# One block of eight of the first relational sum made on chip, and the edge-feature stage placed inside the norm after it

## What was changed

In the first relational sum, from set 28 on and for 17 quads, GpSimd gathers seven blocks of eight. The eighth block of each of a quad's four sets is made on chip: 25 picks take its source rows from H as columns, VectorE multiplies them by eight masks of the edge type, TensorE multiplies each part by its relation's matrix and sums the eight in PSUM, and the messages are copied out, transposed and copied into the ring. The plan of the pairs that runs beside this sum moves to earlier sets and other buffers. The edge-feature stage becomes part of the norm: VectorE adds only the second relational sum to X there, the bias having been added to X inside the second sum, and TensorE, ScalarE and GpSimd do the edge products beside the norm. The weights of the queries move from the norm to the beginning of the second relational sum.

```diff
         def stage_sum(name, table, bias, aside, plan):
 
-            RG, RM, GROUPS_N = 16, 4, -(-ST // 4)
+            RG, RM, NS, GROUPS_N, Q0, QUADS = 16, 4, 8, -(-ST // 4), 7, ST // 16
+            COUNT = QUADS - Q0
...
+            def gathers(g):
+
+                return 7 if 4 * Q0 <= g < 4 * QUADS else min(8, 2 * ST - 8 * g)
+
+            def chunks(s):
+
+                q, v = (s + 1) // 4 + 1 - Q0, (s + 1) % 4
+                return [(q, c) for c in range(*((0, 8), (8, 16), (16, NT), (0, 0))[v])] if 0 <= q < COUNT else []
+
+            def ends(s, v):
+
+                q = s // 4 + 1 - Q0
+                return s % 4 == v and 0 <= q < COUNT
...
+                    sp.dma_start(WR, rel_w[0]).then_inc(s_wr, 16)
+                    for q in range(COUNT):
+                        if q >= 2:
+                            sp.wait_ge(sel_act, NA * (q - 1))
+                            sp.wait_ge(sel_dve, ND * (q - 1))
+                            sp.wait_ge(part_done, q - 1)
+                        for dst, rows in ((SRC, "src"), (TYP, "etype")):
+                            rows = t[rows][0:16 * QUADS].rearrange("(q u v) e -> q u v e", u=4, v=4)
+                            sp.dma_start(dst[q % 2].rearrange("p (u e) -> p u e", u=4),
+                                         rows[Q0 + q, :, 3, P:2 * P].unsqueeze(0).to_broadcast([P, 4, P])
+                                         ).then_inc(s_src[q % 2], 16)
...
+                    def distance(j):
+
+                        q, c = j // NA, ACT_TILES[j % NA]
+                        if j % NA == 0:
...
+                        nc.scalar.activation(DIST[j % 2], SRC[q % 2], ACT.Abs, bias=away[:, c:c + 1]
+                                             ).then_inc(dist_done, 1)
...
+                    def select(j):
+
+                        i = NT * (j // NA) + ACT_TILES[j % NA]
+                        act.wait_ge(dist_done, j + 1)
+                        if i >= NS:
+                            act.wait_ge(pick_done, i - NS + 1)
+                        nc.scalar.activation(SEL[i % NS], DIST[j % 2], ACT.Relu, bias=ones[:, 0:1], scale=-1.0
+                                             ).then_inc(sel_act, 1)
+
+                    def messages_out(q):
+
+                        act.wait_ge(message_done, q + 1)
+                        nc.scalar.copy(TURN, BANK).then_inc(out_done, 1)
+
+                    def messages_in(q):
+
+                        act.wait_ge(turn_done, q + 1)
+                        g = 4 * (Q0 + q)
+                        act.wait_ge(sum_done, g + 3 - RG + 7)
+                        o = (g % RG) * 1024
+                        nc.scalar.copy(G[:, o:o + 4096].rearrange("p (g k) -> p g k", g=4)[:, :, 7 * D:8 * D], v3(BANK)
+                                       ).then_inc(made, 1)
...
-                        for c in range(8 * g, min(8 * g + 8, 2 * ST)):
+                        for c in range(8 * g, 8 * g + gathers(g)):
...
+                    def select(q, c):
+
+                        i = NT * q + c
+                        if c == DVE_TILES[0]:
+                            dve.wait_ge(s_src[q % 2], 32 * (q // 2 + 1))
+                        if i >= NS:
+                            dve.wait_ge(pick_done, i - NS + 1)
+                        dve.tensor_scalar(SEL[i % NS], SRC[q % 2], node[:, c:c + 1], None, ALU.is_equal
+                                          ).then_inc(sel_dve, 1)
+
+                    def relation_parts(q):
+
+                        dve.wait_ge(s_src[q % 2], 32 * (q // 2 + 1))
+                        dve.wait_ge(pick_done, NT * (q + 1))
+                        for r in range(R_REL):
+                            ins = dve.scalar_tensor_tensor(PART[r], TYP[q % 2], float(r), BANK, ALU.is_equal, ALU.mult)
+                        ins.then_inc(part_done, 1)
+
                     for s in range(SETS):
                         if s in parts:
                             parts[s]()
+                        for q, c in chunks(s):
+                            if c in DVE_TILES:
+                                select(q, c)
                         m = M[s % RM]
                         if s >= RM:
                             dve.wait_ge(sum_done, s - RM + 1)
@@ -1189,10 +1318,42 @@
                             ins = dve.tensor_scalar(m[:, k * P:(k + 1) * P], iota_row[:], drel[:, c:c + 1],
                                                     wgt[:, c:c + 1], ALU.is_equal, ALU.mult)
                         ins.then_inc(m_done, 1)
+                        if ends(s, 2):
+                            relation_parts(s // 4 + 1 - Q0)
...
+                    def pick(q, c):
+
+                        i = NT * q + c
+                        if c in DVE_TILES:
+                            pe.wait_ge(sel_dve, ND * q + DVE_TILES.index(c) + 1)
+                        else:
+                            pe.wait_ge(sel_act, NA * q + ACT_TILES.index(c) + 1)
+                        if c == 0 and q:
+                            pe.wait_ge(made, q)
+                        nc.tensor.matmul(BANK, H[:, c * D:(c + 1) * D], SEL[i % NS], start=(c == 0),
+                                         stop=(c == NT - 1)).then_inc(pick_done, 1)
+
+                    def messages(q):
+
+                        if q == 0:
+                            pe.wait_ge(s_wr, 16)
+                        pe.wait_ge(part_done, q + 1)
+                        for r in range(R_REL):
+                            ins = nc.tensor.matmul(BANK, WR[:, r * D:(r + 1) * D], PART[r], start=(r == 0),
+                                                   stop=(r == R_REL - 1))
+                        ins.then_inc(message_done, 1)
+
+                    def turn(q):
+
+                        pe.wait_ge(out_done, q + 1)
+                        for u in range(4):
+                            ins = nc.tensor.transpose(BANK[:, u * P:(u + 1) * P], TURN[:, u * P:(u + 1) * P], ident[:])
+                        ins.then_inc(turn_done, 1)
+
                     pe.wait_ge(s_first, 16)
                     for b in range(7):
                         nc.tensor.matmul(PS[:, b * 512:(b + 1) * 512], ident[:], first, start=True, stop=True)
@@ -1200,11 +1361,15 @@
                     for s in range(SETS):
                         if s in parts:
                             parts[s]()
+                        if ends(s, 3):
+                            turn(s // 4 + 1 - Q0)
                         tiles = load_tiles(mybir.EngineType.PE, ntile, s * 4, NT - 1)
                         at = load_tiles(mybir.EngineType.PE, pos, s * 4, 4 * RG - 1)
                         pe.wait_ge(m_done, s + 1)
                         if s < GROUPS_N:
-                            pe.wait_ge(full[s % RG], 128 * (s // RG) + 16 * min(8, 2 * ST - 8 * s))
+                            if s % 4 == 0 and 0 <= s // 4 - Q0 < COUNT:
+                                pe.wait_ge(made, s // 4 - Q0 + 1)
+                            pe.wait_ge(full[s % RG], 16 * sum(gathers(g) for g in range(s % RG, s + 1, RG)))
                         for u, (n, e) in enumerate(zip(tiles, at)):
                             acc = PS[:, bass.ds(n * D, D)]
                             for g in range(2):
@@ -1213,6 +1378,10 @@
                                                        G[:, bass.ds(e * (2 * D) + g * D, D)],
                                                        start=False, stop=True, skip_group_check=True)
                         ins.then_inc(sum_done, 1)
+                        if ends(s, 2):
+                            messages(s // 4 + 1 - Q0)
+                        for q, c in chunks(s):
+                            pick(q, c)
...
```

```diff
+                            beside.gpsimd(pool)
                         then.gpsimd(pool)
+                        if beside:
+                            beside.gpsimd_last(pool)
 
                 @block.vector
                 def _(dve):
                     ch = Chain(name + "_c", dve)
+                    if beside:
+                        beside.vector(dve)
                     ch(dve.tensor_reduce(mu, v3(X[:]), AX_X, ALU.add))
                     ch(dve.tensor_scalar(mu, mu, 1.0 / D, None, ALU.mult))
...
                         nc.scalar.activation(sq[:, a * D:b * D], H[:, a * D:b * D], ACT.Square).then_inc(s_sq, 1)
                     act.wait_ge(s_var, 1)
                     nc.scalar.activation(std, var, ACT.Sqrt).then_inc(s_std, 1)
+                    if beside:
+                        beside.scalar_out(act, sq)
...
-                            then.tensor_first(pe)
-                        transpose_tiles(pe, H, s_h, s_t)
+                        if beside:
+                            beside.tensor(pe)
+                        transpose_tiles(pe, H, s_h, s_t, beside.s_out if beside else None)
                         if then:
                             then.tensor(pe, s_te)
 
-        def transpose_tiles(pe, src, s_in, s_out):
```

(60 more changed lines are left out.)

## The computation

```
h = relu(layernorm(x))
x = x + gat(h, src, dst)                         # first layer
h = relu(layernorm(x))
H = einsum('ni,rio->nro', h, einsum('rb,bio->rio', comp1, V1))
m = H[src, etypes] * edge_weight[:, None]        # one message per edge
h1 = relu(segment_sum(m, dst, 3125) + bias1)     # first relational sum
x = x + relational_conv(h1, comp2, V2, bias2)    # same form, second sum
h = relu(layernorm(x))                           # norm n2
x = x + transformer_conv(h, src, dst)
h = relu(layernorm(x))
e = relu(bn(edge_attr @ w1 + b1)) @ w2 + b2      # edge features
agg_edge = segment_sum(e, dst, 3125)             # added to h
x = x + mlp(h + agg_edge + segment_sum((h + agg_edge)[src], dst, 3125))
```

## The kernel as it stood

| | |
|---|---|
| time, median of 3 | 5568.07 us (5562.93 to 5568.13) |
| profiled execution | 5566.18 us, span 5564.5 us |
| PE busy | 3871.1 us, 70% |
| DVE busy | 2740.8 us, 49% |
| ACT busy | 2314.2 us, 42% |
| POOL busy | 3839.8 us, 69% |
| gathers of the first relational sum (L1171, 782) | 761.4 us busy |
| its sums (L1212, 1664 records) | 359.4 us busy |
| picks of the last sum (L1358, 1200 records) | 542.5 us busy |
| mean granted TensorE clock | 0.807 |

### Its profile

One profiled execution on the slowest core, in us unless ns is written; L12 is line 12 of the kernel. 1 busy time (PEld: TensorE's weight loads), 2 busy tenths in 40 slices (PEclk: granted clock), 3 DMA queues, 4 the chain that ended last, 5 costly groups with the idle time before them and its releaser, 6 DMA issues. The chain is left out here.

```text
span 5564.5 us, 77284 instructions
## 1 busy us (share of the span) xinstructions
PE 3871.1 (70%) x20656; PEld 3102.3 (56%) x20656; DVE 2740.8 (49%) x9085; ACT 2314.2 (42%) x4851; POOL 3839.8 (69%) x3983
## 2 busy tenths in 40 slices
PE   3888888755333333777877776666766676988885
PEld 2666666634333333577777764655665663555554
DVE  4677777752232222434444455777777764332222
ACT  3665565210000000333333335556665636866662
POOL 6777777517777777477777755777777725777774
PEclk7888888677556556877787778999999988999997
DMA  5444434332222211422222216555555512222221
GB/s 132 115 116 115 115 115 113 100 133 79 52 54 52 53 52 52 142 60 60 60 60 60 60 54 184 159 158 159 159 160 159 159 29 73 60 60 60 60 58 41
DMA packets 404081, 521.01 MB, mean 94 GB/s; under 512 B 102664, under 2 KB 288436, under 8 KB 403276
## 3 DMA queue, kind: packets, MB, share of 16 engines
q0 software_dynamic: 126592, 262.15, 18.8%
q1 hardware_dynamic: 274380, 253.55, 15.2%
q10 hardware_dynamic: 2689, 0.36, 0.1%
HBM read 469.67 MB, written 46.01 MB: 93 GB/s over the span
## 5 line engine op out<-in xcount | busy, mean ns | idle before, releaser
L1861 POOL DMA_INDIRECT arena<-tab_x,idx_a x880 | 831.4, 945 | 313.6 <-issue 267.0
L1171 POOL DMA_INDIRECT arena<-tab_rel,idx_b x782 | 761.4, 974 | 393.0 <-issue 238.0
L770 POOL DMA_INDIRECT arena<-tab,idx_a x784 | 776.6, 991 | 244.8 <-issue 237.7
L529 POOL DMA_INDIRECT arena<-tab_rel,idx_b x782 | 742.8, 950 | 268.0 <-issue 230.7
L1267 POOL DMA_INDIRECT arena<-tab_h,idx_a x686 | 659.2, 961 | 268.5 <-issue 208.8
L1212 PE MATMUL PS<-arena,att 128*128 x1664 | 359.4, 405 | 594.7 <-DMA arena<-tab_rel,idx_b 578.9
L1212 PEld LDWEIGHTS PS<-arena,att 128*128 128x128 f32 x1664 | 335.9, 309 | 619.3 <-issue 619.3
L1189 DVE TENSOR_SCALAR att<-iota_row,drel,wgt 128x128 f32<-128x128 f32 x832 | 223.3, 369 | 693.2 <-PE PS L1212 693.2
L1358 PE MATMUL PS<-arena,H 128*128 128x512 f32 x1200 | 542.5, 606 | 11.7 <-ACT arena L1304 11.7
L628 DVE TENSOR_TENSOR arena<-arena,PS 128x128 f32 x832 | 240.9, 290 | 569.4 <-PE PS L591 482.6
L587 PE MATMUL PS<-arena,att 128*128 x1664 | 365.3, 359 | 205.1 <-POOLq L535 168.8
(11 more groups left out here) (404 smaller groups left out, 8306.8 us busy)
## 6 DMA issues: line engine op xcount, KB each, us to landing
arena<-pair_d SPq DMA_DIRECT2D x220, 256.0 KB
arena<-tab_u SPq DMA_DIRECT2D x880, 64.0 KB
arena<-drel_rows SPq DMA_DIRECT2D x104, 512.0 KB
tab_rel<-arena SPq DMA_DIRECT2D x50, 512.0 KB
arena<-tab_rel,idx_b POOLq DMA_INDIRECT x1564, 2.5
arena<-tab_x,idx_a POOLq DMA_INDIRECT x880
arena<-tab,idx_a POOLq DMA_INDIRECT x784
arena<-tab_h,idx_a POOLq DMA_INDIRECT x686
```

The lines of the kernel that those rows point to most:

```text
L529: pool.indirect_dma_start(out=G[:, o:o + D], out_offset=None, in_=table, in_offset=bass.IndirectOffsetOnAxis(ap=idx_row[:, c:c + 1], axis= ...
L770: pool.indirect_dma_start(out=G[:, o:o + 136], out_offset=None, in_=tab0, in_offset=bass.IndirectOffsetOnAxis(ap=idx_src[:, 8 * s + k:8 * ...
L1171: pool.indirect_dma_start(out=G[:, o:o + D], out_offset=None, in_=table, in_offset=bass.IndirectOffsetOnAxis(ap=idx_row[:, c:c + 1], axis= ...
L1861: pool.indirect_dma_start(out=G[:, o:o + D], out_offset=None, in_=tab_x, in_offset=bass.IndirectOffsetOnAxis(ap=idx_pair[:, 4 * g + u:4 * ...
```

## Forecast, written ahead of the run

TensorE, no longer GpSimd's gathers, was taken to bound the relational sum at about 46 us per quad. A loss of 37 us there less 27 us gained in the norm gave 10 us slower, 5578 us, range 5515 to 5622.

## On the chip

Change in run time: +2.1%.

The changed kernel took 5692.8 us, the median of 9 runs from 5659.83 to 5712.67, against 5568.59 us in 10 runs before: a ratio of 1.0211, with a 95% interval of 1.0185 to 1.0237. That is 124 us slower by the medians and outside the range that was given. The nine runs spread over 53 us: the fastest has a mean granted TensorE clock of 0.858, the slowest of 0.849. The profiled execution took 5690.31 us.

What follows compares the result with a forecast made beforehand.

Steps and rivals of the forecast that it cites:

- a loss of 37 us in the relational sum: Relational sum: 17 quads at 46 us plus an end of 28 us, 810 us against 773 before.
- a gain of 27 us in the norm: Edge stage and norm: 41.8 us up to the first normalised rows before, about 14 us after the change.
- TensorE's own work: Relational sum, per quad: picks 22.6, sums 8.8, messages 7.2, transposes 0.6 us, about 38 to 39 us.
- TensorE becomes the limit of the quad, not GpSimd: Relational sum: TensorE's 38 to 39 us per quad plus waits exceed four sets of seven gathers, 35.8 us.
- the waits themselves: Relational sum, TensorE per quad: 4 to 5 us for one-hots, 2 to 3.5 for masked parts, 1 for copy and turn.
- The way to the other side: Relational sum: waits overlap better, quad 42.5 us, sum gains 22 us, kernel 5519 us with the norm; faster 0.40.

## Afterwards

### Why the prediction was wrong

The forecast was 5578 us, 10 us slower, between 5515 and 5622, with a loss of 37 us in the relational sum and a gain of 27 us in the norm. The kernel took 5692.8 us against 5568.6. The direction was right, with a chance of 0.46 for slower against 0.40 for faster, and so was the place of the loss; two terms were mis-sized, TensorE's own work in the relational sum and the gain in the norm.

**The main cause.** In the relational sum TensorE waits for VectorE, and after most of these waits it runs at a lower clock. VectorE's order puts the eight one-hots of a set behind selects that wait for picks issued just before, so TensorE stands still 4.65 us per quad for them and 3.3 us for the masked parts, and in the stretches looked at the sums and messages right after ran at a mean granted clock of 0.57 to 0.64. A quad took 51.0 us, where its gathers took 40.9 before. With the one-hots made ahead of the selects, and nothing else changed, the kernel took 5536.59 us, 156 us less than the changed kernel and 0.5% less than the kernel before (ratio 0.9948, 0.9931 to 0.9964): the wait of 4.65 us was gone and TensorE's own work per quad was 4.5 us shorter, at a granted clock of 0.97 to 1.00. With all eight blocks gathered again and the rest of the change kept, the kernel took 5565.91 us, ratio 1.0001: the whole loss came from the made blocks.

**Right: TensorE becomes the limit of the quad, not GpSimd.** The prediction said that 68 gathers fewer would not pay because TensorE's picks, messages, sums and waits exceed four sets of seven gathers (35.8 us). In the trace GpSimd waits 176.8 us for TensorE.

**Right: the waits themselves.** It put 4 to 5 us on the one-hots, 2 to 3.5 on the parts and 1 on copy and turn; they measured 4.65, 3.3 and 0.7. A masked part, whose picked rows are read from PSUM, took 0.68 us, where 0.51, the time of a select from SBUF, had been the lower bound.

**Wrong: TensorE's own work at 38 to 39 us per quad; it was 42.7.** Its terms (22.6 for picks, 8.8 for sums, 7.2 for messages, 0.6 for transposes) add up to 39.2; picks took 22.8, sums 10.4, messages 8.9. They were read from the last sum, where TensorE stands idle for only 3.2 us per quad (67.5 us over 20.8) and shows a granted clock of 0.95; there a matmul record of a pick takes 605 ns and of a sum 296. In the changed sum a message takes 706 ns and a sum 330. Waits and work were added as if independent, but most waits also slowed what followed: 16 sum records took 3.14 us at a granted clock of 0.62 after a wait of 2.75 us, and 1.95 us at 1.00 without one. With the one-hots made first the same work took 38.2 us per quad, so its size was right for a TensorE at full clock. The forecast's terms with its waits add up to 46 to 49 us, of which it took the low end; the quad came out at 51.0, and 5 us over 17 quads are 85 us of the loss. The Trainium skill, in "TensorE: Matmul & The Clock Gate" (the section on HAM oscillation), says that gaps in TensorE's work bring its clock down to half and that the matmuls after a gap then begin slow. This trace agrees in most quads: the means of the stretches after these waits (0.57 to 0.64) lie between the two levels of 1.2 GHz (0.5) and 2.4 GHz (1.00), and in one of them messages showed 0.64 over 4.8 us and 1.00 over the next 4.0. But the wait for the masked parts, about 3.3 us in every quad, was followed by messages of 7.1 us in three quads of this kernel and of 8.83 in the other 14. With the one-hots first it was followed by messages of 7.13 us in eleven of 17. So its length alone does not settle whether the clock falls; what does stays open.

**Wrong: the norm gives 27 us back; it gave 6.6 up to its normalised rows, and nothing that the time shows.** The sum took VectorE's instructions at the lengths that they had before, and did not ask what GpSimd now does beside them. Adding the second relational sum to X took 8.93 us where 3.49 was the length without GpSimd's product beside it, scaling 25 means 7.38 instead of 0.18 beside a GpSimd memset, the normalised rows 10.65 instead of 3.90 beside a GpSimd addition. With GpSimd's three instructions held back until the normalised rows were done, and the blocks gathered, the three were short again and the kernel took 5542.36 us, 24 us less than with GpSimd early. The first normalised rows then came 15.8 us after the start, close to the 14 that the prediction had named. The Trainium skill, in "SBUF — State Buffer" (the section "SBUF: two separate sides"), says that VectorE and GpSimd share a pair of ports that one instruction holds alone, for VectorE instructions with two SBUF inputs against a GpSimd instruction that reads SBUF, or for those in a two-port mode. The trace agrees: the two long ones with two SBUF inputs stood beside GpSimd instructions that read SBUF, while the reduction at 3433.8 us, with one input, ran beside the memset in its usual 3.49 us. Whether the scaling of 25 means, also with one input but held up by the memset, was in a two-port mode no run here shows.

**The way to the other side** was named as waits that overlap better, with a quad of 42.5 us and 5519 us in all. The blocks as changed do not do that; with the one-hots first the quad took 41.7 us and the sums ended 23.3 us earlier than before (22 had been named), but the kernel took 5536.6 us, as the norm's 27 us were not there.

### What to carry to other kernels

When TensorE is made the limit, add to its work every wait in the order of the engine that feeds it, and take the work's own time at the clock that such waits leave, not at that of a stage with fewer of them. In an in-order queue, put the work that the limiting engine needs next ahead of work that itself waits for that engine. Before moving work to GpSimd beside VectorE, see which VectorE instructions on the critical path will run beside it.

### What was not expected of the hardware

The clock's part was as large as the waits': per quad, removing 4.65 us of waiting shortened the same matmuls by 4.5 us. Yet a wait of 3.25 us was followed by messages of 7.13 us in some quads and of 8.83 in others. A VectorE instruction on 25 numbers per partition, 0.18 us alone, took 7.38 us and ended with the memset of 10.85 us beside it (3437.31 + 7.38 = 3444.69, 3433.81 + 10.85 = 3444.66), while the reduction ahead of it was not held up.
